# Router columns inside the shared gate product, later weight splits, gates on two engines, full factors, a new order

## The diff under test

Six parts:

- The router's 16 columns are appended to the gate weights, so that the shared expert's product (j = 0) yields 64 gate rows and 16 router rows in `pg`; the router's own three products go. The next gate product waits until ScalarE has copied the router rows.
- The constants load in two groups: six that the attention needs, then six with the expert weights. The two splits of expert weights become steps inside the first attention.
- GpSimd's factors for the previous block are stored in full, so that no operand of that product is broadcast.
- In the last turn VectorE multiplies gates 4, 6 and 8, GpSimd the rest.
- The transposed gates, not the router's product, wait for the value blocks that leave `m1`.
- All lists of steps have a new order.

```diff
 TURN = dict(
-    PE=[("scores", 0), ("logits",), ("gate_w", 0), ("logits_t",), ("scores", 1), ("up", 0), ("down", 5),
-        ("gate_w", 1), ("down", 6), ("down", 7), ("gates_t",), ("gate_w", 2), ("up", 1), ("scores", 2), ("up", 2),
-        ("qk",), ("gate_w", 3), ("pv", 0), ("down", 8), ("scores", 3), ("gate_w", 4), ("up", 3), ("pv", 1),
-        ("down", 0), ("gate_w", 5), ("down", 1), ("pv", 2), ("gate_w", 6), ("up", 4), ("pv", 3), ("up", 5),
-        ("heads_t",), ("down", 2), ("proj",), ("gate_w", 7), ("down", 3), ("v",), ("up", 6), ("down", 4),
-        ("up", 7), ("gate_w", 8), ("up", 8), ("x1_t",)],
-    ACT=[("scores", 0), ("logits",), ("silu", 0), ("logits_t",), ("silu", 1), ("scores", 1), ("gates_t",),
-        ("silu", 2), ("exp", 0), ("exp", 1), ("scores", 2), ("silu", 3), ("exp", 2), ("q", 0), ("keep",),
-        ("silu", 4), ("scores", 3), ("silu", 5), ("exp", 3), ("q", 1), ("q", 2), ("q", 3), ("silu", 6), ("k",),
-        ("heads_t",), ("silu", 7), ("store",), ("v", 0), ("v", 1), ("x1",), ("silu", 8), ("v", 2), ("x1_t",),
+    PE=[("scores", 0), ("gate_w", 0), ("down", 5), ("logits_t",), ("scores", 1), ("down", 6), ("gate_w", 1),
+        ("up", 0), ("down", 7), ("gates_t",), ("gate_w", 2), ("scores", 2), ("up", 1), ("gate_w", 3), ("qk",),
+        ("pv", 0), ("up", 2), ("scores", 3), ("gate_w", 4), ("down", 8), ("up", 3), ("gate_w", 5), ("pv", 1),
+        ("down", 0), ("up", 4), ("pv", 2), ("gate_w", 6), ("down", 1), ("pv", 3), ("up", 5), ("heads_t",),
+        ("gate_w", 7), ("proj",), ("down", 2), ("down", 3), ("up", 6), ("v",), ("down", 4), ("up", 7),
+        ("gate_w", 8), ("up", 8), ("x1_t",)],
+    ACT=[("scores", 0), ("logits",), ("silu", 0), ("logits_t",), ("scores", 1), ("silu", 1), ("gates_t",),
+        ("exp", 0), ("silu", 2), ("scores", 2), ("exp", 1), ("silu", 3), ("exp", 2), ("scores", 3), ("silu", 4),
+        ("q", 0), ("q", 1), ("q", 2), ("silu", 5), ("exp", 3), ("q", 3), ("keep",), ("silu", 6), ("k",),
+        ("heads_t",), ("silu", 7), ("store",), ("v", 0), ("x1",), ("silu", 8), ("v", 1), ("x1_t",), ("v", 2),
         ("v", 3)],
...
 FILL = dict(
-    PE=[("qk",), ("scores", 0), ("scores", 1), ("scores", 2), ("scores", 3), ("pv", 0), ("pv", 1), ("pv", 2),
+    PE=[("scores", 0), ("scores", 1), ("qk",), ("scores", 2), ("pv", 0), ("scores", 3), ("pv", 1), ("pv", 2),
         ("pv", 3), ("heads_t",), ("proj",), ("v",), ("x1_t",)],
-    ACT=[("scores", 0), ("exp", 0), ("scores", 1), ("scores", 2), ("exp", 1), ("scores", 3), ("exp", 2), ("q", 0),
-        ("k",), ("exp", 3), ("q", 1), ("q", 2), ("q", 3), ("heads_t",), ("v", 0), ("v", 1), ("x1",), ("v", 2),
-        ("x1_t",), ("v", 3)],
-    DVE=[("scores", 0), ("scores", 1), ("exp", 0), ("scores", 2), ("exp", 1), ("scores", 3), ("pv", 0), ("exp", 2),
-        ("pv", 1), ("exp", 3), ("pv", 2), ("pv", 3), ("proj",), ("x1_t",)],
...
-    PE=[("down", 5), ("logits",), ("logits_t",), ("up", 0), ("down", 6), ("gate_w", 0), ("down", 7), ("down", 8),
-        ("gate_w", 1), ("gates_t",), ("gate_w", 2), ("up", 1), ("gate_w", 3), ("up", 2), ("gate_w", 4), ("up", 3),
-        ("gate_w", 5), ("up", 4), ("down", 0), ("gate_w", 6), ("up", 5), ("down", 1), ("gate_w", 7), ("up", 6),
-        ("down", 2), ("up", 7), ("down", 3), ("gate_w", 8), ("up", 8), ("down", 4)],
-    ACT=[("logits",), ("logits_t",), ("silu", 0), ("silu", 1), ("silu", 2), ("gates_t",), ("silu", 3), ("silu", 4),
-        ("silu", 5), ("silu", 6), ("silu", 7), ("store",), ("silu", 8), ("keep",)],
-    DVE=[("router", 0), ("router", 1), ("silu", 0), ("router", 2), ("router", 3), ("silu", 1), ("residual",),
-        ("up", 0), ("norm",), ("silu", 2), ("up", 1), ("silu", 3), ("up", 2), ("silu", 4), ("up", 3), ("silu", 5),
-        ("up", 4), ("silu", 6), ("up", 5), ("up", 6), ("silu", 7), ("up", 7), ("silu", 8), ("up", 8)],
-    POOL=[("gate", 1), ("gate", 2), ("gate", 3), ("gate", 4), ("norm",), ("gate", 5), ("gate", 6), ("gate", 7),
-        ("gate", 8)],
+    PE=[("down", 5), ("gate_w", 0), ("logits_t",), ("up", 0), ("down", 6), ("down", 7), ("gate_w", 1),
+        ("gates_t",), ("down", 8), ("up", 1), ("gate_w", 2), ("gate_w", 3), ("down", 0), ("up", 2), ("gate_w", 4),
+        ("up", 3), ("gate_w", 5), ("up", 4), ("down", 1), ("up", 5), ("down", 2), ("gate_w", 6), ("up", 6),
+        ("down", 3), ("gate_w", 7), ("up", 7), ("down", 4), ("gate_w", 8), ("up", 8)],
+    ACT=[("logits",), ("silu", 0), ("logits_t",), ("silu", 1), ("gates_t",), ("silu", 2), ("silu", 3), ("silu", 4),
+        ("silu", 5), ("silu", 6), ("silu", 7), ("keep",), ("silu", 8), ("store",)],
+    DVE=[("router", 0), ("router", 1), ("silu", 0), ("router", 2), ("router", 3), ("silu", 1), ("up", 0),
+        ("residual",), ("norm",), ("silu", 2), ("up", 1), ("silu", 3), ("up", 2), ("silu", 4), ("up", 3),
+        ("up", 4), ("silu", 5), ("up", 5), ("gate", 4), ("silu", 6), ("up", 6), ("gate", 6), ("silu", 7),
+        ("up", 7), ("silu", 8), ("up", 8), ("gate", 8)],
+    POOL=[("gate", 1), ("gate", 2), ("gate", 3), ("gate", 5), ("norm",), ("gate", 7)],
...
-        alibi_prev = sb("alibi_prev", [128, G, W])
+        alibi_prev = sb("alibi_prev", [128, G * SBT * W])
...
             load_xt(0)
             load_x(0)
-            for dst, src in ((ident[:, :], ident_in), (pick_prev[:, :], pick_in),
+            for dst, src in ((pick_prev[:, :], pick_in),
                              (alibi_own[:, :, :], own_in.rearrange("p (g w) -> p g w", g=G)),
-                             (alibi_prev[:, :, :], prev_in.rearrange("p (g w) -> p g w", g=G)),
+                             (alibi_prev[:, :], prev_in),
                              (pbias[:, :], proj_b.rearrange("(a n) -> a n", a=1).broadcast_to([128, C])),
-                             (wp[:, :], wp_t), (gw[:, :], gate_w),
-                             (gbias[:, :], gate_b.rearrange("(n a) -> n a", a=1)), (ramp[:, :], ramp_in)):
-                sp.dma_start(dst, src).then_inc(const_in, 16)
-
-            for dst, src in ((wg, w_gate), (wu, w_up), (wd[:, :, :], w_down.rearrange("p (c d) -> p c d", d=C)),
+                             (ident[:, :], ident_in), (wp[:, :], wp_t)):
+                sp.dma_start(dst, src).then_inc(att_in, 16)
+
+            for dst, src in ((wg, w_gate), (wu, w_up), (gbias[FF:FF + E, :], gate_b.rearrange("(n a) -> n a", a=1)),
+                             (ramp[:, :], ramp_in), (wd[:, :, :], w_down.rearrange("p (c d) -> p c d", d=C)),
                              (wd_sh[:, :], w_down_sh)):
-                sp.dma_start(dst, src).then_inc(const_in, 16)
+                sp.dma_start(dst, src).then_inc(ffn_in, 16)
...
-                        pool.tensor_tensor(p_prev[:, t % 2], pt[:, t % 2],
-                                           alibi_prev[:, :, :].rearrange("p g (a w) -> p g a w", a=1)
-                                           .broadcast_to([128, G, SBT, W]), ALU.mult).then_inc(prev_done, 1)
+                        pool.tensor_tensor(p_prev[:, t % 2].rearrange("p g s w -> p (g s w)"),
+                                           pt[:, t % 2].rearrange("p g s w -> p (g s w)"), alibi_prev[:, :],
+                                           ALU.mult).then_inc(prev_done, 1)
...
-                act.activation(gw_hi[:, :], gw[:, :], ACT.Copy).then_inc(const_act, 1)
-                act.activation(wg_hi[:, :], wg, ACT.Copy).then_inc(const_act, 1)
-                act.activation(wu_hi[:, :], wu, ACT.Copy).then_inc(const_act, 1)
+            def attention_up():
+                pass
...
+                    if kind == "weights":
+                        act.wait_ge(ffn_in, FFN_IN)
+                        w, hi = ((wg, wg_hi), (wu, wu_hi))[step[1]]
+                        act.activation(hi[:, :], w, ACT.Copy).then_inc(const_act, 1)
...
-                        act.wait_ge(lg_mm, bf + 1)
-                        act.activation(lt[:, :], m1[0:E, :], ACT.Identity, bias=gbias[:, 0:1]).then_inc(lg_out, 1)
+                        act.wait_ge(gate_mm, NC_ * bf + 1)
+                        act.activation(lt[FF:FF + E, :], pg[FF:FF + E, :], ACT.Identity,
+                                       bias=gbias[FF:FF + E, 0:1]).then_inc(lg_out, 1)
...
+                    if kind == "weights":
+                        lo, w, hi = ((wg_lo, wg, wg_hi), (wu_lo, wu, wu_hi))[step[1]]
+                        dve.wait_ge(const_act, step[1] + 1)
+                        dve.tensor_tensor(lo[:, :], w, hi[:, :].bitcast(F32), ALU.subtract).then_inc(const_dve, 1)
+                    elif kind == "gate":
+                        j = step[1]
+                        dve.wait_ge(gates_in[0 if j <= E // 4 else 1], 32 * bf + 32)
+                        dve.wait_ge(hid_done, NC_ * bf + j + 1)
+                        dve.tensor_tensor(hid[:, j, :], hid[:, j, :], gate_rows[:, j - 1, :],
+                                          ALU.mult).then_inc(gated_late, 1)
...
+                            if j == 0:
+                                c1 += E
```

(125 more changed lines are left out.)

## What the kernel has to compute

```python
# attention: 16 heads of 8, causal, sliding window of 32, ALiBi slopes
qkv = x @ qkv_w.T + qkv_b
attn = softmax(mask(q @ k.T * SCALE + slopes * rel))
x = layernorm(x + (attn @ v) @ proj_w.T + proj_b)
# feed-forward: one shared expert and 16 routed ones of width 64, top 2
r = sigmoid(x @ gate_w + gate_b)
values, indices = top_k(r, 2); values = values / sum(values)
def mlp(x, wg, wu, wd): return (silu(x @ wg) * (x @ wu)) @ wd
y = x + mlp(x, shared...) + sum(values * mlp(x, chosen experts...))
x = layernorm(x + y)
```

## Where the time went without the edit

| | |
|---|---|
| time, median of 3 (range) | 402.87 us (402.58 to 406.82) |
| the profiled execution: time, span | 403.27 us, 401.4 us |
| PE busy (weight loads beside it) | 326.5 us, 81% (249.9 us) |
| DVE busy | 276.0 us, 69% |
| ACT busy | 210.8 us, 53% |
| POOL busy | 204.7 us, 51% |
| chain of work that ended last | PE 35%, ACT 24%, DVE 15%, issue 14%, POOL 9% |
| granted TensorE clock, 20 to 35 us, 35 to 55 us, 55 to 63 us | 1.00, 0.74, 0.50 |

### Profiler output for the unedited kernel

One profiled execution on the slowest core, in us unless ns is written; L12 is line 12 of the kernel. 1 busy time (PEld: TensorE's weight loads), 2 busy tenths in 40 slices (PEclk: granted clock), 3 DMA queues, 4 the chain that ended last, 5 costly groups with the idle time before them and its releaser, 6 DMA issues.

```text
span 401.4 us, 9936 instructions
## 1 busy us (share of the span) xinstructions
PE 326.5 (81%) x3560; PEld 249.9 (62%) x3560; DVE 276.0 (69%) x677; ACT 210.8 (53%) x444; POOL 204.7 (51%) x180
## 2 busy tenths in 40 slices
PE   3256448789899898999899889988998889987691
PEld 1134335567586776767577757775877777765481
DVE  1036625984598858896798769885988589967542
ACT  2912645364834684477545773479346844343131
POOL 4105521474616872586446752686169625961091
PEclk9999757998999999999999999999999999999997
DMA  5610010280108201550138020902081006300740
GB/s 156 215 35 0 3 53 1 68 174 3 53 4 187 53 26 54 119 119 26 52 74 164 11 68 20 216 3 78 3 190 19 28 0 140 77 26 1 153 87 26
DMA packets 21863, 27.96 MB, mean 70 GB/s; under 512 B 2065, under 2 KB 11089, under 8 KB 21841
## 3 DMA queue, kind: packets, MB, share of 16 engines
q1 hardware_dynamic: 21840, 27.67, 29.6%
HBM read 25.30 MB, written 2.36 MB: 69 GB/s over the span
## 4 chain that ended last, share of the span: by engine, by line
PE 35%; ACT 24%; DVE 15%; issue 14%; POOL 9%; DMA 1%; ACTq 0%; SPq 0%; POOLq 0%; DVEq 0%
ACT vbd L472 7%; PE pd L700 6%; PE sc L754 5%; POOL sf L369 4%; POOL p_prev L376 3%; ACT k_groups L442 3%; ACT x L492 3%; PE pg L668 3%; PE m L797 2%; ACT q_heads L449 2%; ACT ob L482 2%; PE m L732 2%; DVE ga L581 2%; ACT th L419 2%; POOL hid L383 2%
## 5 line engine op out<-in xcount | busy, mean ns | idle before, releaser
L383 POOL TENSOR_TENSOR hid<-hid,gate_rows 128x512 f32<-128x512 f32 x64 | 81.7, 1285 | 40.8 <-DVE hid L588 22.2
L419 ACT ACTIVATE th<-pg 128x512 f32<-128x512 f32 (+1 forms) x72 | 42.9, 596 | 99.3 <-PE pg L670 98.8
L369 POOL TENSOR_TENSOR sf<-sf,mx 128x512 f32<-128x512 f32 x32 | 33.5, 1048 | 88.0 <-DVE mx L607 86.4
L376 POOL TENSOR_TENSOR p_prev<-pt,alibi_prev 128x512 f32<-128x512 f32 x32 | 56.7, 1770 | 25.3 <-DVE pt L613 25.3
L700 PEld LDWEIGHTS pd<-wd,hid 128*128 128x128 f32 x512 | 63.7, 191 | 6.1 <-POOL hid L383 2.5
L700 PE MATMUL pd<-wd,hid 128*128 128x128 f32 x512 | 66.9, 277 | 0.0
L754 PE MATMUL sc<-k_groups,q_heads 128*128 128x256 f32 (+1 forms) x256 | 62.0, 387 | 6.0 <-DVE sf L603 5.4
L581 DVE SCALAR_TENSOR_TENSOR ga<-th,pg 128x512 f32<-128x512 f32 (+1 forms) x72 | 49.2, 684 | 22.0 <-ACT th L419 19.0
L588 DVE SCALAR_TENSOR_TENSOR hid<-ga,pu 128x512 f32<-128x512 f32 (+1 forms) x72 | 49.1, 682 | 13.4 <-PE pu L670 13.0
L754 PEld LDWEIGHTS sc<-k_groups,q_heads 128*128 128x128 f32 x256 | 47.0, 197 | 15.0 <-issue 9.0
L668 PE MATMUL pg<-xh,wg_hi 128*128 128x512 f32 (+1 forms) x72 | 35.7, 496 | 7.6 <-DVE ga L581 6.9
(11 more groups left out here) (97 smaller groups left out, 556.9 us busy)
## 6 DMA issues: line engine op xcount, KB each, us to landing
gate_rows<-gates_scratch SPq DMA_DIRECT2D x32, 512.0 KB, 8.1
xtin<-in_xt SPq DMA_DIRECT2D x8, 256.0 KB, 9.9
xtv<-in_xt SPq DMA_DIRECT2D x8, 256.0 KB, 2.7
xin<-in_x SPq DMA_DIRECT2D x8, 256.0 KB, 3.1
out<-ob SPq DMA_DIRECT2D x8, 256.0 KB, 2.2
hid<-in_w_gate SPq DMA_DIRECT2D x1, 544.0 KB, 4.6
hid<-in_w_up SPq DMA_DIRECT2D x1, 544.0 KB, 5.4
wd<-in_w_down SPq DMA_DIRECT2D x1, 512.0 KB, 5.4
```

The source lines that it names most:

```text
L369: pool.tensor_tensor(flat, flat, mx[:, t % 2, :].rearrange("p (a w) -> p a w", w=1) .broadcast_to([128, G * SBT, W]), ALU.subtract).then_i ...
L376: pool.tensor_tensor(p_prev[:, t % 2], pt[:, t % 2], alibi_prev[:, :, :].rearrange("p g (a w) -> p g a w", a=1) .broadcast_to([128, G, SBT ...
L383: pool.tensor_tensor(hid[:, j, :], hid[:, j, :], gate_rows[:, j - 1, :], ALU.mult).then_inc(gated, 1)
L419: act.activation(th[0:rows, j % 2, :], pg[0:rows, :], ACT.Tanh, scale=0.5).then_inc(tanh_out, 1)
```

## A guess before measuring

The prediction took TensorE as most bound in a steady turn, 36.80 of 40 us busy. Start, turns and end summed as 402.9 - 8 - 7 - 1.5 = 386.4, say 386 us, 8 times in 10 between 377 and 396.

## Timing with the edit

The edit saved 2.5% of the run time.

| | before | after |
|---|---|---|
| time, median (range) | 403.3 us (402.58 to 406.82) | 393.99 us (392.49 to 395.69) |
| ratio after / before, 95% interval | | 0.9746, [0.9693, 0.98] |
| span of the profiled execution | 401.4 us | 390.7 us |
| busy PE, DVE, ACT, POOL | 326.5, 276.0, 210.8, 204.7 us | 324.3, 277.2, 213.2, 200.3 us |
| chain of work that ended last: PE, ACT, DVE, POOL | 35%, 24%, 15%, 9% | 26%, 23%, 29%, 5% |

The account below looks back on a forecast made before the run.

Parts of the forecast that it names:

- Start: Before the first scores: no wait for splits or expert weights gains 9.7 us, less 1.5 us taken back, net 8 us.
- Steady turns: In the turn repeated for each batch: removed products, a shorter wait and GpSimd's product gain 1.2 us over six turns, 7 us.
- removed products: In each steady turn on TensorE: the router's own three products go, counted at half of 471 ns each, 0.7 us.
- The wait that was to shrink: On TensorE ahead of the router's products: the wait for value blocks, 0.9 us a turn, can shrink.
- GpSimd's full factors: GpSimd's previous-block product falls from 1770 to 1285 ns, 0.5 us four times a turn, perhaps once on the path.
- End: In the last batch: sharing the gates with VectorE shortens GpSimd's run of 5.02 us for four, gaining 1.5 us.
- The strongest way to the other side: Router's result shares the gate products' bank, lengthening six turns by 2.5 us: 15 lost against 9.5 gained, 408 us; slower 0.04.

## Afterwards

### Why the prediction was right in range and 8 us short

The main cause of the gain is the start: the attention of the first batch no longer waits for expert weights and their splits. The first scores leave PSUM at 18.77 us instead of 28.61, and ScalarE's copy of the first batch's transposed x (`xh`, once in each batch, so that one turn is counted from `xh` to `xh`) starts at 53.30 instead of 61.67. With the start put back alone, the kernel took 400.9 us instead of 393.99, or 0.994 of the kernel before instead of 0.9746, so about three quarters of the gain come from there.

That the time still fell into the range is in part luck. Of 8.5 us forecast for the turns and the end, turns 3 to 6 gave 0.4, and turn 7 and the end took 2.2 back; 4.2 us came from the first two turns, where no step of the prediction had placed them.

- **Start, 8 us predicted: right in size.** The step was 9.7 us gained at the first scores and 1.5 taken back, as one split stands ahead of the first exponential. Measured: 9.84, and 8.4 at the first `xh`. The copy of the gate weights (23.94 to 25.05) does stand ahead of the exponential, but accounts for only 1.0 of the 2.7 us between its input (22.27) and its start (24.95); the second scores, ahead of both, hold it for the rest. What takes back the 1.5 us by the first `xh` was not tested.

- **Steady turns, 1.2 us each and 7 us in all: this step failed.** The prediction read TensorE's 36.80 busy of 40 us as a bound and let 0.7 us of removed products, part of a 0.9 us wait and a shorter GpSimd product come off the turn. The repeated turn went from 42.47 to 42.38 us. With the merged product but the old order, an undisturbed turn took 42.47, so the removal alone gave nothing. Taking 1.3 us of other busy time from TensorE shortened the turn by 0.22, 1.3 us from VectorE by 0.08, 2.2 us from ScalarE by 0.79; TensorE and VectorE together gave 0.66, more than twice their sum, and all three 2.66: several chains of nearly equal length run side by side through the turn. Busy time pointed at TensorE (38.42 of 42.37 us), while ScalarE, busy 26.18, gave about twice as much for each microsecond taken away. The wait that was to shrink came back in other places: TensorE's transposes of the router rows wait 8.6 us in all for ScalarE's copy of them (`lt`), where they had waited 2.5. This copy starts 3.60 us behind `xh` (183.46 against 179.86), where it had been 2.74 (195.24 against 192.50), as ScalarE takes its steps in order and eight copies of value blocks and the first scores now lie between the two. The late copy is not by itself what used up the gain: with the merged product in the old order it starts 2.52 us behind `xh`, and the undisturbed turn still took 42.47.

- **GpSimd's full factors, part of the same term: failed.** The prediction took the gate product of two full tiles, 1285 ns, as the price of a product without a broadcast operand. It took 1759 ns, and 1770 before. In the timeline each of the 32 begins 0.04 to 0.45 us behind VectorE's product for the own block, which reads two SBUF tiles (199.17 behind 199.13), and the one gate product that met another such instruction, in the last batch, took 1609 ns where the median is 1286. Gate products beside VectorE products that read one operand from PSUM stayed at 1265 to 1300 ns. GPSIMD Engine Reference of the Trainium skill (Key points) says that GpSimd shares its SBUF interfaces with VectorE, with contention where VectorE reads two SBUF inputs; the rows agree. It was not tested by a run, so this cause is argued, not shown.

- **The first turns, no term of their own in the prediction: 4.2 us.** Turns 1 and 2 fell from 45.04 and 43.32 to 41.81 and 42.38. They stay short with the old start (41.19 and 42.37). With the old order of the turns alone they take 42.84 and 46.25, the second with two stretches at half clock, and the kernel took 398.46 us; so the order accounts for 1.0 of the first turn's 3.2 us. In the kernel before, the granted clock was 0.55 and 0.60 in 92 to 96 us, behind two microseconds in which TensorE was busy 0.93, and the changed kernel shows no such stretch there; with the old order a stretch like it made a later turn 1.2 us longer. That cannot be the whole, as the changed kernel's first turn begins with more half clock than the old one's (0.50 from 53.3 to 62.5 us, against 61.7 to 64.9). The rest of the 3.2 us was not followed, nor were turn 2's 0.9 us, through which both kernels have full clock.

- **End, 1.5 us gained: wrong in sign, by the clock.** The gates' work on two engines was to shorten the end. From the last `xh` to the end it grew from 42.40 to 43.13 us. The new order left TensorE busy only 0.47 of 2 us, and half clock followed (0.50 in 364 to 366 us). In the run with the old order of the turns, the new end had the same lull (0.51 of 2 us) and kept full clock, and it took 41.63 us: 0.8 shorter than before, half of what was forecast. So the step that failed is that the term left the clock out. With the old order of the end and all gates on GpSimd this stretch took 42.0 us, and the kernel 392.79, not clearly apart from 393.99. All of this is one profiled execution each, and the gates were not tried apart from the order.

- **The strongest way to the other side, 408 us by a new order that lengthens each turn by 2.5 us: not so.** The shared bank did not lengthen the repeated turn; turns 3 to 6 are 0.1 us shorter. Turn 7 alone grew, by 1.5 us; the cause of that was not followed.

### What to carry to other kernels

When several engines each run in order through a closed turn, a busy share of 90% does not tell what a saving is worth: lighten one engine, then two at once, and compare with the sum before pricing a change. What a first attention, or any first stage, waits for should be only its own constants; here that was the one step that gained what was forecast. When work is taken off TensorE next to a wait, look at what stands in its place: here a lull of three microseconds that it left was followed by half clock in some turns, 1.2 us each time, more than the 0.6 us of TensorE's busy time that went (38.69 in the undisturbed turn for 39.31).

### What the runs showed of the hardware that was not expected

Removing three short products in the old order of the turns left three microseconds in which TensorE was busy 1.31 us, and half clock followed in two of four turns; in the kernel before, with the products there, it was busy 1.90 in the same three microseconds (0.16, 1.00 and 0.74 from 193.5 to 196.5) and the clock stayed at 1.00. The four successive turns with that lull, equal in their instructions, took 42.47, 43.67, 43.65 and 42.44 us; the first and the last kept their clock. The end of the changed kernel shows the same: behind a lull of 0.47 of 2 us the clock fell to half, and behind one of 0.51, in the run with the old order of the turns, it did not (43.13 and 41.63 us to the end). A GpSimd product of two full tiles took 1286 ns in the median, also beside VectorE products with an operand in PSUM, and 1711 to 1799 ns in all 32 cases beside VectorE's product of two SBUF tiles.
